# Graph kernel with three layer norms: beta added with the first norm, its squares on ScalarE, edge columns kept in DRAM

## The diff under test

Node stage: the first normalized rows x1 are formed on VectorE by one operation for each tile that scales and adds beta (ScalarE did the scaling); GpSimd's addition of beta for the second residual goes, and constants that are subtracted from the biases in the setup take beta out where it isn't wanted. The squares of the first norm are summed by ScalarE with an accumulator output in place of VectorE's statistics. The three short batch operations stand at the end of VectorE's step, and the orders of ScalarE and TensorE change with them. The turned edge columns are stored to DRAM, one store for each end and four groups, and the edge stage loads them by DMA instead of copying them on VectorE and GpSimd. In the edge stage GpSimd adds beta to the rows that it scatters.

```diff
+    src_cols = nc.dram_tensor("src_columns", (EG, P, GROUP), F32, kind="Internal").ap()
+    dst_cols = nc.dram_tensor("dst_columns", (EG, P, GROUP), F32, kind="Internal").ap()
...
+                    dve.tensor_tensor(bias2[:, 4, :], bias2[:, 1, :], beta_b[:, :], ALU.subtract).then_inc(s_centre, 1)
...
+                    dve.tensor_tensor(u1n_bias[:, :], u1_bias[:, :], bank[5][:, 0:1], ALU.subtract).then_inc(s_done, 1)
+                    dve.tensor_tensor(m1_bias[:, :], m1_raw[:, :], bank[6][:, 0:1], ALU.subtract).then_inc(s_done, 1)
...
+                    pe.matmul(bank[5][:, 0:1], w_u1x[:, :], beta_col[:, :], start=True, stop=True).then_inc(s_fold, 1)
+                    pe.matmul(bank[6][:, 0:1], w_m1s[:, :], beta_col[:, :], start=True, stop=True).then_inc(s_fold, 1)
...
         def batch_halves(dve, n, slot, B):
-            st, mid, mv = B["st"][:, slot], B["mid"], B["mv"][:, slot]
+            st, mid, mv = B["st"][:, slot, BN], B["mid"][:, BN], B["mv"][:, slot, BN]
             dve.tensor_tensor(mv[:, :, :, 0:2], st[:, :, :, 1:3], st[:, :, :, 4:6], ALU.add).then_inc(b_half, 1)
             dve.tensor_tensor(mid[:, :, :, 0], st[:, :, :, 1], st[:, :, :, 4], ALU.subtract).then_inc(b_half, 1)
...
-        def tail_scale(dve, g, n, slot, B, xb_rows, c_xb, count):
+        def tail_scale(dve, g, n, slot, B, residual):
 
             dve.wait_ge(b_rs, n + 1)
             dve.wait_ge(t_w, g.n + 1)
-            dve.wait_ge(c_xb, count)
             for j in range(QUAD):
                 w = B["w"][:, g.slot, j, :]
-                ins = dve.scalar_tensor_tensor(w, w, B["rs"][:, slot, NORM2, j:j + 1], xb_rows[:, j, :],
+                ins = dve.scalar_tensor_tensor(w, w, B["rs"][:, slot, NORM2, j:j + 1], residual[:, j, :],
                                                ALU.mult, ALU.add)
             ins.then_inc(t_y, 1)
...
-        def tail_residual(pool, g, B, x1_rows):
-            need(pool, t_y, g.n - 1)
-            pool.tensor_tensor(B["xb"][:, g.slot % 2], x1_rows, along(beta_b), ALU.add).then_inc(t_xb, 1)
...
+            def turned(turn, k):
+
+                return {3: (turn + 1, SRC), 1: (turn, DST)}.get(k, (None, None))
...
+                    def keep(e, end):
+                        sp.wait_ge(e_ts[end], e + 1)
+                        sp.dma_start(kept[end][bass.ds(e, 1)].rearrange("o p c -> (o p) c"), e_t[:, end, :]).then_inc(e_kept[end], 16)
+
                     def turn_of(turn):
 
                         load(turn + 1, 0)
+                        if has_edges(turn):
+                            keep(turn, SRC)
+                            keep(turn, DST)
...
                     def step(turn, k):
-                        ahead = has_edges(turn + 1) and k >= 2
-                        if ahead:
-                            indices(turn + 1, k - 2)
                         g = at(turn, k, ADD)
-                        if g.real:
-                            pool.wait_ge(c_x1, g.n + 1)
-                            tail_residual(pool, g, B, rows_of(x1, g))
-                        if ahead:
-                            gather(k - 2)
+                        if has_edges(turn + 1) and k % 2 == 0:
+                            indices(turn + 1, k // 2)
                         if g.real:
                             tail_gamma(pool, g, B)
+                        if has_edges(turn + 1):
+                            gather(k // 2, (0, 1) if k % 2 == 0 else (2, 3))
...
                     def step(turn, k):
-                        g = at(turn, k, ADD)
-                        if g.real:
-                            pe.wait_ge(c_hid, g.n + 1)
-                            need(pe, t_v, g.n)
-                            pe.matmul(pV[:, :], ones_b[:, :], along(u2b3), start=True, stop=False)
-                            for j in range(QUAD):
-                                ins = pe.matmul(pV[:, j * F:(j + 1) * F], hid_t[:, g.slot % 2, j * P:(j + 1) * P],
-                                                w_u2[:, :], start=False, stop=(j == QUAD - 1))
-                            ins.then_inc(c_V, 1)
-                        g = at(turn, k, 4)
-                        if g.real:
-                            pe.wait_ge(c_x1t, g.n + 1)
-                            need(pe, c_hid, g.n)
-                            pe.matmul(pU[:, :], w_u1x[:, :], x1_t[:, g.slot % 2, :], start=True, stop=True).then_inc(c_U, 1)
+                        g = at(turn, k, 3)
+                        if g.real:
+                            pe.wait_ge(c_x1, g.n + 1)
+                            need(pe, c_x1t, g.n)
+                            for j in range(QUAD):
+                                ins = pe.transpose(pX[:, j * P:(j + 1) * P], rows_of(x1, g)[:, j, :], ident[:, :])
+                            ins.then_inc(c_X, 1)
                         g = at(turn, k, 1)
                         if g.real:
                             pe.wait_ge(c_xt, g.n + 1)
@@ -630,6 +655,11 @@
                                 ins = pe.matmul(to[:, j * F:(j + 1) * F], x_t[:, g.slot % 2, j * P:(j + 1) * P],
                                                 w_self_id[:, :], start=False, stop=(j == QUAD - 1))
                             ins.then_inc(c_S, 1)
+                        g = at(turn, k, 3)
+                        if g.real:
+                            pe.wait_ge(c_x1t, g.n + 1)
+                            need(pe, c_hid, g.n)
+                            pe.matmul(pU[:, :], w_u1x[:, :], x1_t[:, g.slot % 2, :], start=True, stop=True).then_inc(c_U, 1)
                         g = at(turn, k, 0)
                         if g.real:
                             pe.wait_ge(s_x[g.slot // 2], 16 * (g.turn + 1))
...
-                        g = at(turn, k, 3)
-                        if g.real:
-                            pe.wait_ge(c_x1, g.n + 1)
-                            need(pe, c_x1t, g.n)
-                            for j in range(QUAD):
-                                ins = pe.transpose(pX[:, j * P:(j + 1) * P], rows_of(x1, g)[:, j, :], ident[:, :])
...
-                        if has_edges(turn) and k in (1, 2):
-                            pe.wait_ge(e_got[k - 1], 64 * (turn + 1))
-                            need(pe, e_ts, 2 * turn + k - 1)
-                            need(pe, e_kept, 2 * turn + k - 1)
-                            for j in range(QUAD):
-                                ins = pe.transpose(pE[:, j * P:(j + 1) * P], e_rows[:, QUAD * (k - 1) + j, :], ident[:, :])
-                            ins.then_inc(e_T, 1)
...
+                        if isinstance(turn, int) and turn == 0 and k == 0:
+                            turn_rows(0, SRC)
+                        e, end = turned(turn, k)
+                        if end is not None and has_edges(e):
+                            turn_rows(e, end)
+                        if has_edges(turn) and k == 2:
+                            pe.wait_ge(e_ts[DST], turn + 1)
...
+                                to = pL[:, j * RH:(j + 1) * RH]
+                                pe.matmul(to, e_t[:, SRC, j * P:(j + 1) * P], w_log_s[:, :], start=True, stop=False)
+                                ins = pe.matmul(to, e_t[:, DST, j * P:(j + 1) * P], w_log_d[:, :], start=False, stop=True)
                             ins.then_inc(e_L, 1)
+                        g = at(turn, k, 3)
+                        if g.real:
+                            pe.wait_ge(c_hid, g.n + 1)
+                            need(pe, t_v, g.n)
+                            pe.matmul(pV[:, :], ones_b[:, :], along(u2n3), start=True, stop=False)
+                            for j in range(QUAD):
+                                ins = pe.matmul(pV[:, j * F:(j + 1) * F], hid_t[:, g.slot % 2, j * P:(j + 1) * P],
+                                                w_u2[:, :], start=False, stop=(j == QUAD - 1))
+                            ins.then_inc(c_V, 1)
...
                     def step(turn, k):
-                        g = at(turn, k, 4)
+                        n, slot, real = batch(turn, k, 1)
+                        if real:
+                            before = at(turn, k, 2)
+                            if before.real:
+                                act.wait_ge(b_sq, before.n + 1)
+                            batch_root(act, n, slot, B, slice(NORM1, NORM3 + 1))
+                        g = at(turn, k, 3)
+                        if g.real:
+                            act.wait_ge(c_X, g.n + 1)
+                            need(act, c_U, g.n - 1)
+                            act.copy(x1_t[:, g.slot % 2, :], pX[:, :]).then_inc(c_x1t, 1)
+                        g, (n, slot, _) = at(turn, k, 1), batch(turn, k)
+                        if g.real:
+                            act.wait_ge(c_S, g.n + 1)
+                            need(act, b_sq, g.n)
+                            for j in range(QUAD):
```

(184 more changed lines are left out.)

98 lines of the change are left out of this document (53 added, 45 removed).

## The computation

```python
x = _layernorm(x + _L0_gnn_ref(x, edge_index, edge_type_4, ...))        # 4 relations, 8 heads
# _L1_gnn_ref(x, ...), with src, dst = edge_index:
msg_in = jnp.concatenate([x[src], x[dst], edge_attr], axis=-1)
msgs = jnp.maximum(msg_in @ mW1 + mb1, 0.0) @ mW2 + mb2
agg = segment_sum(msgs, dst) / clip(count, 1.0)                          # 0 where no edge arrives
upd = jnp.maximum(concatenate([x, agg]) @ uW1 + ub1, 0.0) @ uW2 + ub2
upd = upd + x
upd = (upd - mean) * rsqrt(var + 1e-5) * gamma + beta
x = _layernorm(x + upd)
```

## Baseline

| | us |
|---|---|
| median of 3 runs | 1601.2 |
| the runs | 1599.82 to 1608.84 |
| span of the profiled execution | 1603.6 |

### Profiler output for the unedited kernel

The page is one execution under the profiler, slowest core; times in us unless marked ns, Lnnn a source line. Parts: engine busy times, 40 slices in busy tenths (PEclk is TensorE's granted clock), DMA queues, the critical chain, the costliest instruction groups (busy, mean ns, idle before and its releaser), DMA issues. The chain is left out here.

```text
span 1603.6 us, 25921 instructions
## 1 busy us (share of the span) xinstructions
PE 1131.2 (71%) x6280; PEld 825.1 (51%) x6280; DVE 1373.1 (86%) x3980; ACT 837.8 (52%) x1888; POOL 991.7 (62%) x1026
## 2 busy tenths in 40 slices
PE   0678787887888787861138778778778209999880
PEld 0566666666666565641125555556555105565550
DVE  3499999999999999998977999999999715877672
ACT  0567677777777776763104565555655202333331
POOL 1676767676767676740001677777777754777775
PEclk9988989998989998975559998999999658999996
DMA  3533434343434343422000111111111143444321
GB/s 59 164 114 134 141 132 142 132 142 131 144 131 144 127 147 119 153 68 67 2 13 21 36 41 50 46 38 54 41 47 41 33 114 106 124 128 131 115 64 35
DMA packets 80092, 147.24 MB, mean 92 GB/s; under 512 B 14342, under 2 KB 42923, under 8 KB 80038
## 3 DMA queue, kind: packets, MB, share of 16 engines
q1 hardware_dynamic: 63122, 114.70, 21.9%
q0 software_dynamic: 16304, 31.62, 7.0%
q10 hardware_dynamic: 616, 0.35, 0.1%
HBM read 77.05 MB, written 71.27 MB: 92 GB/s over the span
## 5 line engine op out<-in xcount | busy, mean ns | idle before, releaser
L583 POOL DMA_INDIRECT e_rows<-in_x_dram,e_idx x200 | 196.3, 982 | 54.9 <-issue 41.8
L622 PE MATMUL bank<-x_t,w_u1x 128*128 128x512 f32 x196 | 129.3, 746 | 104.2 <-ACT x_t L687 103.5
L435 POOL TENSOR_TENSOR n_xb<-x,beta_b 128x512 f32<-128x512 f32 x98 | 124.3, 1268 | 113.9 <-DVE n_w L426 78.4
L445 ACT ACTIVATE o_out<-n_w,n_nm,n_rs 128x128 f32<-128x128 f32 x392 | 164.9, 521 | 12.4 <-DVE n_nm L416 11.4
L1026 PE MATMUL bank<-w_rel,s_t 128*128 128x512 f32 x200 | 111.8, 665 | 56.6 <-DVE val L1093 48.7
L389 DVE SCALAR_TENSOR_TENSOR n_mid<-n_mid 128x12 f32<-128x12 f32 x104 | 140.5, 1351 | 0.2
L440 POOL TENSOR_TENSOR n_w<-n_v,gamma_b 128x512 f32<-128x512 f32 x98 | 124.7, 1273 | 25.2 <-DVE n_v L410 24.3
L630 PEld LDWEIGHTS bank<-w_self_id,x_t 128*128 128x128 f32 x784 | 123.3, 224 | 19.1 <-issue 14.6
L1210 POOL TENSOR_TENSOR ent<-ent 128x512 f32<-128x512 f32 x100 | 124.6, 1262 | 12.6 <-DVE ent L1102 10.6
L1227 POOL DMA_INDIRECT x_rows<-x_e,put_ix x100 | 113.9, 1139 | 29.1 <-issue 26.9
L630 PE MATMUL bank<-w_self_id,x_t 128*128 128x128 f32 x784 | 121.7, 307 | 0.0
(11 more groups left out here) (249 smaller groups left out, 3334.8 us busy)
## 6 DMA issues: line engine op xcount, KB each, us to landing
x_in<-in_x_dram SPq DMA_DIRECT2D x49, 512.0 KB, 4.0
x_rows<-x SPq DMA_DIRECT2D x48, 512.0 KB
out_dram<-o_out SPq DMA_DIRECT2D x48, 512.0 KB
same_g<-same_run SPq DMA_DIRECT2D x25, 256.0 KB, 3.6
reached_rows<-x_e SPq DMA_DIRECT2D x25, 256.0 KB, 2.4
more_h<-more_of_run SPq DMA_DIRECT2D x25, 256.0 KB
rcnt_h<-inverse_count SPq DMA_DIRECT2D x25, 256.0 KB
xl_r<-reached_rows SPq DMA_DIRECT2D x25, 256.0 KB
```

Source lines behind the costliest of these rows:

```text
L435: pool.tensor_tensor(B["xb"][:, g.slot % 2], x1_rows, along(beta_b), ALU.add).then_inc(t_xb, 1)
L445: ins = act.activation(out_rows[:, j, :], B["w"][:, g.slot, j, :], ACT.Identity, bias=B["nm"][:, g.slot % 2, j:j + 1], scale=B["rs"][:, sl ...
L583: pool.indirect_dma_start(e_rows[:, j, :], None, x[:, :], bass.IndirectOffsetOnAxis(ap=e_idx[:, j:j + 1], axis=0)).then_inc(e_got[half], 16)
L622: pe.matmul(pU[:, :], w_u1x[:, :], x1_t[:, g.slot % 2, :], start=True, stop=True).then_inc(c_U, 1)
```

## Timing with the edit

The kernel now needs 3.3% less time.

The kernel takes 1549.65 us (1547.57 to 1551.54, 4 runs) against 1603.37 us before (1599.82 to 1608.84, 4 runs): ratio 0.9665, 95% interval 0.9642 to 0.9687, some 54 us less. The profiled execution spans 1544.7 us against 1603.6 us, 58.9 us less.

What follows compares the result with a forecast made beforehand. VectorE was taken to bound the node stage (513.9 of 520 us busy) and to be 98% busy in the edge stage. Node 49 us saved, edge +10, setup +2: sum -37 us, 1564 us, 8 times in 10 between 1532 and 1608.

Steps and rivals of the forecast that it cites:

- the new place of the short operations: Node stage: the spread, moved to the end of VectorE's step where gamma is long done, gives back some 1.3 us.
- The node term: Node stage: 6.25 us a group in place of 6.75, 98 x 0.5 = 49 us saved.
- The price of the spread: Node stage, VectorE: the spread takes 1.46 us in the mean; moved, it should give back some 1.3 us.
- The reciprocal: Node stage, VectorE: it may wait 0.3 us for gamma after the short operations move.
- the new scaling: Node stage, VectorE: four statistics go (0.96 us), four operations that scale and add beta come (1.17 us): +0.2 us.
- where one operation needs the result of the one before it: Node stage, VectorE: dependent short operations, now back to back, cost some 0.2 us.
- The loop through squares, hidden layer and second product: Node stage, ScalarE and TensorE: 6.25 us a group; at worst 6.9 us, 15 us lost, kernel 1626 us; slower overall 0.18.
- VectorE's own need: Node stage: VectorE's time per group, without waiting for the second product, falls to about 6.1 us.
- The edge term: Edge stage: +0.4 us a step over 25 steps, +10 us.
- GpSimd's new addition ahead of z_e: Edge stage: the add of beta stands ahead of the z_e sum (1.27 us), for which VectorE's next statistics wait.
- VectorE's column copy: Edge stage: VectorE loses its copy, 0.83 us a step.
- The 2 us of longer setup: Setup, ahead of the node stage: the longer setup may add 2 us.

## Looking back

### Why the forecast held, and where its sum was off

The forecast said faster, 1564 us within 1532 to 1608; measured were 1549.65 us. The direction and the main mechanism were right. Two terms were mis-sized, two small terms did not come, and the errors of the two stages offset each other in part: by the profile setup and node stage gave 80.1 us and not 47, and the rest of the kernel cost 21.2 us and not 10.

**The main cause.** In the node stage VectorE sets the pace, and its operations with two sources in SBUF stood still while GpSimd did arithmetic. The change takes these waits away: the spread, a short VectorE operation of the batched norms, fell from 1.46 to 0.17 us a group, the group from 6.75 to 5.88 us, and setup and node stage together from 732.9 to 652.8 us, -80.1 us. That the wait is real, and not a slow operation, was shown by a copy of the spread put beside GpSimd's gamma product in the kernel after: the same instruction on the same 8 elements took 1.13 us there and 0.17 us at the end of the step, and the kernel took 115.5 us more, of which 98 times 1.13 are 111 us. The Trainium skill, SBUF — State Buffer, "SBUF: two separate sides", states an exclusive lock on a port pair that VectorE shares with GpSimd, for operations with two SBUF inputs among others. The trace agrees for the spread (1.13 us beside gamma), for the halves (3.05 us beside two GpSimd operations with only the short operations moved, 0.17 us elsewhere) and for the scaling of two SBUF tiles (2.73 to 2.88 us for four with only beta cut, 1.14 us elsewhere), and for the statistics and the reciprocal, of one source each, which ran beside gamma at their usual 0.28 and 0.21 us.

**Which part of the change did it.** The forecast put the gain down to the new place of the short operations (halves, spread, variance). That step failed as a sole cause. With these operations moved alone, the kernel before took 1589.61 us, 13 us less: the halves then waited in the spread's place, 1.07 us. With GpSimd's addition of beta cut to 16 columns alone it took 1607.8 us, a little more: four gathers ahead of the gamma product made that late, and the second scaling met it, 0.54 us a tile for 0.35. Both edits together, with the gathers spread two a step behind gamma, freed VectorE: 1515.47 us, 90.7 us out of the node stage, with no work moved between VectorE and ScalarE. So it is the timetable of GpSimd against VectorE's operations of two SBUF sources that gained, as a whole; no run had just two of the three edits, so whether each is needed is not shown. This kernel leaves beta out of the second residual, and forming x1 with beta in VectorE's one operation for each tile is how the change gets rid of GpSimd's addition and keeps beta. The swap of statistics for squares gained nothing by itself that these runs show. Nor was it TensorE's clock, which rose from 0.90 to 1.00 of 2.4 GHz in this stage: the two kernels with one edit had 0.94 to 0.95 and gained 13 us and nothing.

**The node term: 49 us forecast, 80 us measured.** The price of the spread was right (1.3 us a group forecast, 1.46 - 0.17 = 1.29 measured). Left out were the other waits of the same kind, read from groups of the same window: the halves 0.44 to 0.18 us and the variance 0.37 to 0.17 us, and in one step of four the logit addition, 0.52 to 0.29 us. Together they are 0.27 + 0.20 + 0.06 = 0.53 us a group. The reciprocal was charged 0.3 us for meeting gamma and paid nothing. These savings did not come in full either, for the group is 0.87 us shorter and not 1.8 less 0.2 for the new scaling: VectorE, idle 0.08 us a group before, was idle 0.42 us after, mostly where one operation needs the result of the one before it (forecast: 0.2 us), and its rows overlapped less, 0.5 us a group for 1.1. The loop through squares, hidden layer and second product was feared to hold the step at 6.25 us; ScalarE's squares, accumulator reads included, took 1.15 us for four (281 and 212 ns each, overlapping), VectorE waited for TensorE nowhere in the node stage for any length, and the step was 5.88 us, below even the 6.1 us that the forecast gave as VectorE's own need (its terms add up to 6.15).

**The edge term: 10 us forecast, 17.2 us measured between the first and last scan.** The forecast added 1.27 us for GpSimd's new addition ahead of z_e, the sum that VectorE's statistics read, and took off 0.83 us for VectorE's column copy, in each step. The first came by half: VectorE waited 0.57 us a step for z_e (11.9 us in 21 steps). The copy (14.3 us in 21 steps before) did go, but VectorE's operation val then waited 14.7 us in as many steps for the products that TensorE makes for it, which before was 0.7 us. That wait is the term the forecast lacked. TensorE paused 3.5 to 4.1 us ahead of two of these products in 15 of 23 steps, before in all but one 1.2 to 2.9 us, and in 12 of them made the two in 1.6 to 2.1 us and not 1.13, before in 5; in the one pause whose windows were read, the granted clock had fallen from 1.00 to 0.50, which is 1.2 GHz. With the new addition cut to 16 columns the stretch was 397.4 us, so the addition costs 15.8 us, and the freed copy gained nothing (396.0 us before). Putting the z_e sum ahead of the addition did not help either, 1560.56 us: it ended the wait for z_e (20.3 to 3.6 us) and made VectorE's copy of 4 columns, the tails of the scan, wait for GpSimd's sums, 2.3 us in the median and not 1.0. That the longer pause is what lowers the clock is read from the traces, not isolated by a run of its own, and three pauses of 3.8 to 4.0 us were followed by products of 1.12 to 1.31 us. The Trainium skill, TensorE: Matmul & The Clock Gate, "What's actually happening", has an idle engine at 1.2 GHz and a busy one at 2.4; the windows around one such pause agree, with 1.00 in its first 2 us, 0.82 in the next and 0.50 behind it.

**Setup.** The 2 us of longer setup were not there: GpSimd's first operation of the node stage starts at 43.22 us against 43.25. Another 2.6 us lie ahead of the first scan of the edge stage. There the first product waits for its columns to come from DRAM and starts 3.0 us after the last operation of the scan stage; before, when VectorE copied them, it was 1.2 us.

### What to carry to other kernels

A tiny VectorE operation with a mean far above its minimum is a wait: set its rows beside GpSimd's timeline. If it has two SBUF sources, look at every operation of that kind, since moving one only hands the wait to the next; plan GpSimd's arithmetic, its bunches of gathers and VectorE's two-source operations as one timetable. And where a freed engine leaves TensorE a longer pause, look at the granted clock of the products behind that pause before counting the gain.

### What the runs showed that was not expected

A waiting VectorE operation was not let in between GpSimd operations that followed each other without a gap. In the kernel before, once in four steps, the spread (L389) stood through three of them:

```profile
464.57 0.95 POOL L583 DMA_INDIRECT e_rows<-in_x_dram,e_idx  x1 [0.30 <-issue]
...
464.91 4.38 DVE L389 SCALAR_TENSOR_TENSOR n_mid<-n_mid 128x12 f32<-128x12 f32 x1
465.55 1.27 POOL L440 TENSOR_TENSOR n_w<-n_v,gamma_b 128x512 f32<-128x512 f32 x1
466.77 1.26 POOL L435 TENSOR_TENSOR n_xb<-x,beta_b 128x512 f32<-128x512 f32 x1
467.99 1.25 POOL L440 TENSOR_TENSOR n_w<-n_v,gamma_b 128x512 f32<-128x512 f32 x1
```

Its row begins 0.64 us before the first of them, during a gather that arithmetic follows; where a gather was followed by another gather, at 400.03 us, it took 0.15 us. Why the wait starts that early was not tried. A short copy with one source, from SBUF to SBUF, waits too: 4 columns took 0.17 us at the least, 1.02 us in the median and 2.30 us with GpSimd's sum for z_e put ahead of its addition.
